# Turning the next block's rows one place later in the expert phase of a two-layer kernel

## The chip, the cores and the metric

The kernel runs on one core of a Trainium2 chip. The metric is the device time of one execution in microseconds (us). TensorE is called PE here, VectorE DVE, ScalarE ACT, GpSimd POOL and SyncE SP, as in the profile. Times are compared as medians of runs on one chip.

## What is computed

The reference runs two layers over 8 x 512 tokens of 128 features. Each layer is `x = x + s * silu(ffn(layernorm(x)))`, where `s` is an attention in layer 0 and a recurrent scan in layer 1. The change lies in the feed-forward part of layer 1, a mixture of 8 experts of which each token uses two:

```python
# L1_ffn: 8 experts, top 2, each with up to 1281 places for (token, choice) pairs
buf = jnp.zeros((E, capacity, H)).at[flat_e, slot].add(dispatched)
h = jax.nn.silu(jnp.einsum('ech,ehf->ecf', buf, w1))        # H = 128 -> F = 512
out_buf = jnp.einsum('ecf,efh->ech', h, w2)                 # 512 -> 128
pair_out = out_buf[flat_e, slot] * keep[:, None]
combined = jnp.sum(pair_out.reshape(N, K, H) * k_probs[..., None], axis=1)
```

## The kernel before

Three phases follow one another: attention, a mixture phase (layer 0's experts and layer 1's scan) and `expert_phase`, which this change touches. There, each of the 8 experts has 11 columns of 117 gathered rows, cut into three blocks of 4, 4 and 3 columns: 468, 468 and 351 tokens. That makes ALL = 24 blocks; B counts them, and B % 3 gives the size. Each block has FC = 4 groups of 128 hidden units; g = 4B + f counts the groups (96 of them), f = 0 to 3.

All engines run the same loop over g, each with its own instruction list written out in a fixed order, and they meet by semaphores. The steps, with the helper that issues each and the line of its instruction:

- `rows_turned(B)`, PE, L2187: 4 or 3 transposes turn block B's rows into `xps`, one PSUM bank that all blocks share. For B > 0 it waits until `x_low(B-1)` has read the bank.
- `x_high(B)`, ACT, L2147, and `x_low(B)`, DVE, L2245: split `xps` into two float16 parts `xh` and `xl`.
- `up(g)`, PE, L2209 to L2211: three matmuls of the float16 parts into `hps`, a ring of 4 banks. At f = 0 it waits for `x_low(B)`: `pe.wait_ge(xl_done, B + 1)`. It also waits until the bank is free, that is, for `hidl(g-4)`.
- silu(g), ACT, L2160, then `high_part(g)`, ACT, L2141. ACT issues `high_part(g-1)` after silu(g), so the high part of a group comes one iteration later, behind the next group's silu, which waits for the next `up`.
- hidl(g), DVE, L2273: the low float16 part of the hidden values; it waits for `high_part(g)`.
- `down(g)`, PE, L2220 to L2222: three matmuls into `yps`; it is issued XLAG = 4 groups behind `up` and waits for hidl(g).
- `result_out(B)`, ACT, L2153; `result_turned(B)`, PE, L2196; `result_rows(B)`, DVE, L2260 or L2256; then POOL scatters the rows by indirect DMAs, L2125, one for each column. On DVE and PE these steps for block B-2 are issued in block B at f = 1.

DVE also lifts weights of later experts (`split_weights`, L215 and L217) at f = 2 in blocks 1, 4, 7 and 10. After the last block a tail of eight pieces gathers the scattered rows, adds, multiplies and stores the output.

The preparation of block B+1 (`rows_turned`, `x_high`, `x_low`) stands inside block B on all three engines. The functions are printed here.

Of the kernel before, what the change touches and what calls it, by code (L numbers as in the profile page):

```python
# [2032 lines left out]
ALL = E1 * NB  # L2033
# [7 lines left out]
def expert_phase(nc, io, scratch, ident, pre):  # L2041
    with ExitStack() as ctx:
# [33 lines left out]
        def at(B):  # L2076
            return B // NB, B % NB, BLOCKS[B % NB][0], BLOCKS[B % NB][1]

        def cols(B):
            return slice(0, CR * at(B)[3])  # L2080
# [10 lines left out]
        @block.sync  # L2091
        def _(sp):
            for p in range(2):
                sp.wait_ge(pre.s1_out[p], 16 * PASSES)
            kept_rows(sp, scratch, kept, kept_in)
            for e in range(XBUFS, E1):
                sp.wait_ge(row_done, NB * (e - XBUFS + 1))
                for b in range(NB):
                    sp.wait_ge(put[b], put_by(b, e - XBUFS + 1))
                load_places(sp, scratch, pre, e)  # L2100
            for b in range(NB):
                sp.wait_ge(put[b], put_by(b, E1 - 1))
            both = scratch["picked"].rearrange("(k n p t) d -> n p k (t d)", k=K1, p=P, t=TILES)
            for n in range(PIECES):
                sp.dma_start(pick[n], both[n]).then_inc(pick_in[n // 2], 16)
            for b in range(NB):
                sp.wait_ge(put[b], put_by(b, E1))
            for n in range(PIECES):
                sp.dma_start(kept["last"][:, n, :], pieces(scratch["last"])[n]).then_inc(last_in[n], 16)
            for n in range(PIECES):  # L2110
                sp.wait_ge(added, n + 1)
                sp.dma_start(pieces(io["out"])[n], done[n % OUTS][:]).then_inc(out[n % OUTS], 16)
            for j in range(OUTS):
                sp.wait_ge(out[j], 16 * (PIECES // OUTS))
# [19 lines left out]
        @block.scalar  # L2134
        def _(act):
            def high_part(g):
                act.wait_ge(silu_done, g + 1)
                if g >= XRING:
                    act.wait_ge(dn_done, g - XRING + 1)
                n = cols(g // FC)  # L2140
                act.activation(hidh[:, g % XRING, n], hps[:, g % XBANKS, n], ACT.Copy, scale=WS).then_inc(hi_done, 1)  # L2141

            def x_high(B):
                act.wait_ge(xT_full, B + 1)
                if B >= 2:
                    act.wait_ge(up_done, FC * (B - 1))
                act.activation(xh[B % 2][:, cols(B)], xps[:, cols(B)], ACT.Copy).then_inc(xh_done, 1)  # L2147

            def result_out(B):
                act.wait_ge(dn_done, FC * (B + 1))  # L2150
                if B >= 2:
                    act.wait_ge(o_full, B - 1)
                act.activation(yT[B % 2][:, cols(B)], yps[:, B % 2, cols(B)], ACT.Copy).then_inc(yc_done, 1)  # L2153

            x_high(0)
            for g in range(FC * ALL):
                B, f = divmod(g, FC)
                act.wait_ge(up_done, g + 1)
                h = hps[:, g % XBANKS, cols(B)]
                act.activation(h, h, ACT.Silu, scale=1.0 / WS).then_inc(silu_done, 1)  # L2160
                if g:
                    high_part(g - 1)
                if f == 0 and B + 1 < ALL:
                    x_high(B + 1)
                if f == 3 and B:
                    result_out(B - 1)
            high_part(FC * ALL - 1)
            result_out(ALL - 1)
            for n in range(PIECES):
                act.wait_ge(sum_done, n + 1)  # L2170
                if n >= XBANKS:
                    act.wait_ge(added, n - XBANKS + 1)
                act.activation(hps[:, n % XBANKS, :], kept["last"][:, n, :], ACT.Silu).then_inc(g_done, 1)


        @block.tensor
        def _(pe):
            def rows_turned(B):
                e, b, t0, nt = at(B)
                if B == 0:  # L2180
                    pe.wait_ge(pre.first_in, 16)
                else:
                    pe.wait_ge(x_in[e % XBUFS], 16 * (e // XBUFS + 1))
                if B:
                    pe.wait_ge(xl_done, B)
                for t in range(nt):
                    op = pe.transpose(xps[:, CR * t:CR * t + CR], rows_in[e % XBUFS][:, t0 + t, 0:D], ident[0:CR, 0:CR])  # L2187
                op.then_inc(xT_full, 1)

            def result_turned(B):  # L2190
                e, b, t0, nt = at(B)
                pe.wait_ge(yc_done, B + 1)
                if B:
                    pe.wait_ge(row_done, B)
                for t in range(nt):
                    op = pe.transpose(ops[0:CR, P * t:P * t + P], yT[B % 2][:, CR * t:CR * t + CR], ident[:])  # L2196
                op.then_inc(o_full, 1)

            def up(g):
                B, f = divmod(g, FC)  # L2200
                n, u = cols(B), FC * at(B)[0] + f
                if f == 0:
                    if at(B)[1] == 0 and at(B)[0] in (4, 6):
                        pe.wait_ge(pre.wsplit, 2 * (JOBS + 2 + 2 * (at(B)[0] // 2 + 1)))
                    pe.wait_ge(xl_done, B + 1)
                if g >= XBANKS:
                    pe.wait_ge(lo_done, g - XBANKS + 1)
                dst = hps[:, g % XBANKS, n]
                pe.matmul(dst, wuh[:, u, :], xh[B % 2][:, n], start=True, stop=False)  # L2209
                pe.matmul(dst, wuh[:, u, :], xl[B % 2][:, n], start=False, stop=False)  # L2210
                pe.matmul(dst, wul[:, u, :], xh[B % 2][:, n], start=False, stop=True).then_inc(up_done, 1)  # L2211

            def down(g):
                B, f = divmod(g, FC)
                n, u, r = cols(B), FC * at(B)[0] + f, g % XRING
                pe.wait_ge(lo_done, g + 1)
                if f == 0 and B >= 2:
                    pe.wait_ge(yc_done, B - 1)
                dst = yps[:, B % 2, n]
                pe.matmul(dst, wdh[:, u, :], hidh[:, r, n], start=(f == 0), stop=False)  # L2220
                pe.matmul(dst, wdl[:, u, :], hidh[:, r, n], start=False, stop=False)  # L2221
                pe.matmul(dst, wdh[:, u, :], hidl[:, r, n], start=False, stop=(f == FC - 1)).then_inc(dn_done, 1)  # L2222

            rows_turned(0)
            for g in range(FC * ALL):
                B, f = divmod(g, FC)
                if f == 0 and B + 1 < ALL:
                    rows_turned(B + 1)
                up(g)
                if g >= XLAG:  # L2230
                    down(g - XLAG)
                if f == 1 and B >= 2:
                    result_turned(B - 2)
            result_turned(ALL - 2)
            for g in range(FC * ALL - XLAG, FC * ALL):
                down(g)
            result_turned(ALL - 1)

        @block.vector
        def _(dve):  # L2240
            def x_low(B):
                dve.wait_ge(xh_done, B + 1)
                if B >= 2:
                    dve.wait_ge(up_done, FC * (B - 1))
                dve.tensor_tensor(xl[B % 2][:, cols(B)], xps[:, cols(B)], xh[B % 2][:, cols(B)], ALU.subtract  # L2245
                                  ).then_inc(xl_done, 1)
# [17 lines left out]
            x_low(0)  # L2264
            for g in range(FC * ALL):
                B, f = divmod(g, FC)
                if f == 0 and B + 1 < ALL:
                    x_low(B + 1)
                dve.wait_ge(hi_done, g + 1)
                if g >= XRING:  # L2270
                    dve.wait_ge(dn_done, g - XRING + 1)
                n = cols(B)
                dve.scalar_tensor_tensor(hidl[:, g % XRING, n], hps[:, g % XBANKS, n], WS, hidh[:, g % XRING, n],  # L2273
                                         ALU.mult, ALU.subtract).then_inc(lo_done, 1)
                if f == 2 and B in SPLIT_IN:
                    split_weights(dve, pre, JOBS + 1 + SPLIT_IN[B])
                if f == 1 and B >= 2:
                    result_rows(B - 2)
# [91 lines left out]
```

## Time and profile before

| | |
|---|---|
| median of 3 runs | 1138.67 us (1138.65 to 1139.04) |
| profiled execution, own time | 1138.67 us |
| its span | 1136.0 us |
| PE busy over the span | 993.1 us (87%) |
| DVE busy | 877.9 us (77%) |
| ACT busy | 769.6 us (68%) |
| POOL busy | 588.0 us (52%) |
| granted TensorE clock, mean | 0.972 of full |

The busy shares are means over phases with different limits. The expert phase begins with the transposes at 973.28 us and its last `down` matmul starts at 1101.14 us; the rest of the span is the tail. Start times in the rows are counted from the start of the span. A time in brackets at a row's end is how long that engine had been idle, and behind the arrow stands what ended the idling.

### The profile page before, as it was taken

The numbers are of one execution on the slowest core, as the hardware profiler recorded it, in microseconds if no ns is written. First come the engines' busy times: TensorE is split into PE (matmuls) and PEld (weight loads), VectorE is DVE, ScalarE is ACT, GpSimd is POOL, SyncE is SP. The second block draws the span as 40 slices with busy tenths as digits, with TensorE's granted clock in tenths as the row PEclk, the third lists the DMA queues.
The fourth block names the chain that finished last, engine by engine and source line by source line (L and its number), as shares of the span: only waits on it lengthen the run. The fifth ranks groups of instructions, "written<-read, shape, count | busy, mean of one in ns | idle before, by whom it ended". The sixth has DMA issues, their size and how long they took to land. (4 is left out here: it accounts for less than half of the span.)

```text
span 1136.0 us, 18192 instructions
## 1 busy us (share of the span) xinstructions
PE 993.1 (87%) x5032; PEld 417.7 (37%) x5032; DVE 877.9 (77%) x1814; ACT 769.6 (68%) x1460; POOL 588.0 (52%) x613
## 2 busy tenths in 40 slices
PE   4598989898989899968899999999999997799970
PEld 3123333333333332213344444444444433466640
DVE  5599898999899999875867776776767778577665
ACT  1066767676767677756777787777778764688861
POOL 5513333333333322234567786869687764077775
PEclk9999999999999999998999999999999998799995
DMA  2543736040404040358986776778587723522236
GB/s 57 87 97 92 167 110 138 7 91 9 89 10 89 10 81 15 95 159 246 249 216 167 228 202 189 194 213 223 157 237 194 203 78 111 185 60 89 88 105 236
DMA packets 102372, 149.72 MB, mean 132 GB/s; under 512 B 18216, under 2 KB 72088, under 8 KB 101838
## 3 DMA queue, kind: packets, MB, share of 16 engines
q1 hardware_dynamic: 95470, 139.65, 46.7%
q0 software_dynamic: 6272, 8.94, 2.6%
q8 instruction: 36, 0.59, 0.2%
q10 hardware_dynamic: 544, 0.13, 0.2%
q14 instruction: 50, 0.41, 0.1%
HBM read 109.44 MB, written 40.04 MB: 132 GB/s over the span
## 5 line engine op out<-in xcount | busy, mean ns | idle before, releaser
L766 ACT ACTIVATE a_probs<-a_score 128x512 f32<-128x512 f32 x512 | 293.1, 597 | 125.1 <-PE a_score L847 118.5
L944 DVE TENSOR_REDUCE a_mx<-a_mxps 128x2 f32<-128x1024 f32 x256 | 306.1, 1212 | 38.3 <-PE a_mxps L838 37.6
L1558 POOL TENSOR_TENSOR m_hidl<-m_hid,m_hidh 128x512 f16<-128x512 f32 x203 | 235.4, 1170 | 100.5 <-ACT m_hidh L1621 93.6
L1627 ACT ACTIVATE m_h<-m_h 128x512 f32<-128x512 f32 (+1 forms) x264 | 153.5, 582 | 48.4 <-PE m_h L1735 46.9
L1830 DVE TENSOR_TENSOR m_hid<-m_h,p_gates 128x512 f32<-128x512 f32 x196 | 134.0, 686 | 66.6 <-ACT m_h L1627 64.1
L1621 ACT ACTIVATE m_hidh<-m_hid 128x512 f16<-128x512 f32 x203 | 126.1, 621 | 30.9 <-DVE m_hid L1830 22.9
L859 PE MATMUL a_ops<-a_probs,a_vst 128*32 128x512 f32 x1024 | 136.4, 605 | 0.8 <-ACT a_probs L766 0.8
L1713 PE MATMUL m_y<-m_hidh,p_wdh 128*128 128x512 f16 (+1 forms) x264 | 100.4, 380 | 12.3 <-POOL m_hidl L1558 11.2
L2125 POOL DMA_INDIRECT t_picked<-e_yrow,p_rows x77 | 76.8, 997 | 55.6 <-DVE e_yrow L2260 33.2
L847 PE MATMUL a_score<-a_qstack,a_kstack 128*128 128x512 f16 x256 | 96.9, 384 | 8.6 <-ACT a_probs L766 7.0
L847 PE MATMUL a_score<-p_gates,p_raw 128*128 128x512 f16 x256 | 98.6, 387 | 5.9 <-ACT a_probs L766 4.3
L642 POOL TENSOR_TENSOR a_crstd<-a_cvareps,a_neghalf 128x1 f32<-128x1 f32 x32 | 18.6, 582 | 157.5 <-DVE a_cvareps L983 143.6
L1715 PE MATMUL m_y<-m_hidl,p_wdh 128*128 128x512 f16 (+1 forms) x264 | 100.0, 379 | 0.0
L1714 PE MATMUL m_y<-m_hidh,p_wdl 128*128 128x512 f16 (+1 forms) x264 | 100.0, 379 | 0.0
L838 PE MATMUL a_mxps<-p_raw,p_gates 126*128 126x512 f16 x256 | 83.4, 410 | 18.9 <-DVE a_mx L944 11.0
L2273 DVE SCALAR_TENSOR_TENSOR e_hidl<-e_h,e_hidh 128x468 f16<-128x468 f32 (+1 forms) x96 | 57.4, 603 | 33.2 <-ACT e_hidh L2141 32.6
L838 PE MATMUL a_mxps<-a_kstack,a_qstack 126*128 126x512 f16 x256 | 76.5, 380 | 7.0 <-DVE a_mx L944 7.0
L634 POOL TENSOR_TENSOR a_ctx<-a_oT,a_rden 128x128 f32<-128x128 f32 x32 | 14.1, 439 | 122.7 <-DVE a_rden L968 122.7
L1568 POOL DMA_INDIRECT t_slots<-m_rec,m_slot x64 | 64.5, 1007 | 20.5 <-issue 11.1
L847 PEld LDWEIGHTS a_score<-a_qstack,a_kstack 128*128 128x128 f16 x256 | 24.1, 97 | 103.1 <-ACT a_probs L766 91.7
L847 PEld LDWEIGHTS a_score<-p_gates,p_raw 128*128 128x128 f16 x256 | 24.9, 97 | 99.4 <-ACT a_probs L766 87.1
L2160 ACT ACTIVATE e_h<-e_h 128x468 f32<-128x468 f32 (+1 forms) x96 | 50.2, 523 | 16.6 <-PE e_h L2211 16.4
(291 smaller groups left out, 1903.4 us busy)
## 6 DMA issues: line engine op xcount, KB each, us to landing
p_gates<-t_cw SPq DMA_DIRECT2D x256, 256.0 KB, 4.1
t_slots<-p_blank SPq DMA_DIRECT2D x8, 723.9 KB
p_rows<-t_slots SPq DMA_DIRECT2D x7, 723.9 KB
t_qparts<-a_qparts SPq DMA_DIRECT2D x32, 128.0 KB
t_picked<-p_blank SPq DMA_DIRECT2D x8, 512.0 KB
p_raw<-up SPq DMA_DIRECT2D x8, 512.0 KB, 5.6
p_raw<-down SPq DMA_DIRECT2D x8, 512.0 KB, 5.7
a_xin<-x SPq DMA_DIRECT2D x8, 256.0 KB, 3.4
```

The lines of the kernel that those rows point to most:

```text
L766: act.activation(probs[:, kt % 2, g, :], score[:, g % 2, :], ACT.Exp, scale=SCALE / (QS * QS)).then_inc(exp_done, 1)
L838: op = pe.matmul(mxps[:, j % 2, k, :], stack[0][where.p][0:ZROWS, qt, g, at, :], stack[1][where.p][0:ZROWS, :, g, at, :], start=True, stop ...
L847: pe.matmul(score[:, g % 2, :], stack[1][s.p][:, kt, g, tau, :], stack[0][s.p][:, :, g, tau, :], start=True, stop=True).then_inc(score_ful ...
L859: op = pe.matmul(ops[GT * g:GT * g + GT, :], vst[half][:, tau * NG + g, kt, :], probs[:, kt % 2, g, :], start=(kt == 0), stop=(kt == KT - ...
L944: dve.tensor_reduce(mx[ahead % 2][:, j // 2, g:g + 2], mxps[:, j % 2, :, :], AX.X, ALU.max).then_inc(mx_done, 1)
L1558: pool.tensor_tensor(hidl[0:r0, k % r, :], hid[0:r0, k % r, :], hidh[0:r0, k % r, :], ALU.subtract).then_inc(lo_done[0], 1)
L1621: act.activation(hidh[0:r0, k % r, :], gated, ACT.Copy).then_inc(hi_done, 1)
L1627: act.activation(h, h, ACT.Silu, scale=1.0 / WS).then_inc(silu_done, 1)
L1713: pe.matmul(yps[:], wdh[n][0:r0, q, :], hidh[0:r0, r, :], start=(q == 0), stop=False)
L1714: pe.matmul(yps[:], wdl[n][0:r0, q, :], hidh[0:r0, r, :], start=False, stop=False)
L1715: pe.matmul(yps[:], wdh[n][0:r0, q, :], hidl[0:r0, r, :], start=False, stop=(q == NQ[n] - 1)).then_inc(dn_done, 1)
L1830: dve.tensor_tensor(gated, h, gates[:, q % (SLOTS * GROUP), :], ALU.mult).then_inc(mul_done, 1)
```

## The change

The three steps that prepare block B+1 are moved, each on its own engine. On PE, `rows_turned(B+1)` goes from ahead of `up(4B)` to behind `down(4B-4)`. On ACT, `x_high(B+1)` goes from iteration f = 0 to f = 1, with one more silu and one more high part ahead of it. On DVE, `x_low(B+1)` goes from ahead of hidl(4B) to behind hidl(4B+1). Nothing is added or removed.

```diff
@@ scalar
                 if g:
                     high_part(g - 1)
-                if f == 0 and B + 1 < ALL:
+                if f == 1 and B + 1 < ALL:
                     x_high(B + 1)
@@ tensor
                 B, f = divmod(g, FC)
-                if f == 0 and B + 1 < ALL:
-                    rows_turned(B + 1)
                 up(g)
                 if g >= XLAG:
                     down(g - XLAG)
+                if f == 0 and B + 1 < ALL:
+                    rows_turned(B + 1)
                 if f == 1 and B >= 2:
                     result_turned(B - 2)
@@ vector
                 B, f = divmod(g, FC)
-                if f == 0 and B + 1 < ALL:
-                    x_low(B + 1)
                 dve.wait_ge(hi_done, g + 1)
                 if g >= XRING:
                     dve.wait_ge(dn_done, g - XRING + 1)
                 n = cols(B)
                 dve.scalar_tensor_tensor(hidl[:, g % XRING, n], hps[:, g % XBANKS, n], WS, hidh[:, g % XRING, n],
                                          ALU.mult, ALU.subtract).then_inc(lo_done, 1)
+                if f == 1 and B + 1 < ALL:
+                    x_low(B + 1)
                 if f == 2 and B in SPLIT_IN:
                     split_weights(dve, pre, JOBS + 1 + SPLIT_IN[B])
```

## Rows read from the trace of the kernel before

**Rows 1.** Busy time by engine in stretches: stretch, its length, each engine's busy us, clock

```profile
986.08:1093.28 107.20, 107.20 (x656) 67.08 (x654) 77.64 (x133) 94.76 (x210) 72.75 (x73) 1.00 0.25 73
935.00:940.00 5.00, 3.69 (x21) 2.39 (x20) 4.43 (x19) 2.19 (x4) 1.26 (x2) 1.00 0.18 52
955.00:960.00 5.00, 1.69 (x8) 1.13 (x8) 4.69 (x17) 0.00 (x0) 4.72 (x7) 0.86 0.34 108
```

**Rows 2.** Timeline, PE, blocks 9 to 11 (468, 468, 351 tokens): start, length, instruction

```profile
1021.42 0.57 PE L2187 MATMUL e_x<-ident,p_rows 117*128 117x117 f32 x4
...
1021.82 0.36 PE L2209 MATMUL e_h<-e_xh,p_wuh 128*128 128x468 f16 x1
...
1024.34 0.36 PE L2209 MATMUL e_h<-e_xh,p_wuh 128*128 128x468 f16 x1
...
1026.42 0.47 PE L2187 MATMUL e_x<-ident,p_rows 117*128 117x117 f32 x3
...
1026.72 0.36 PE L2209 MATMUL e_h<-e_xh,p_wuh 128*128 128x468 f16 x1
...
1029.42 0.36 PE L2209 MATMUL e_h<-e_xh,p_wuh 128*128 128x468 f16 x1
...
1032.19 0.32 PE L2209 MATMUL e_h<-e_xh,p_wuh 128*128 128x351 f16 x1
...
1034.71 0.31 PE L2209 MATMUL e_h<-e_xh,p_wuh 128*128 128x351 f16 x1
```

**Rows 3.** Timeline, ACT and DVE, of the same blocks

```profile
1024.02 0.65 DVE L2245 TENSOR_TENSOR e_xl<-e_x,e_xh 128x468 f16<-128x468 f32 x1
...
1025.13 0.55 ACT L2160 ACTIVATE e_h<-e_h 128x468 f32<-128x468 f32 x1 [0.22 <-PE e_h L2211]
...
1025.59 0.56 ACT L2141 ACTIVATE e_hidh<-e_h 128x468 f16<-128x468 f32 x1
...
1026.18 0.65 DVE L2273 SCALAR_TENSOR_TENSOR e_hidl<-e_h,e_hidh 128x468 f16<-128x468 f32 x1 [0.59 <-ACT e_hidh L2141]
...
1029.13 0.52 DVE L2245 TENSOR_TENSOR e_xl<-e_x,e_xh 128x351 f16<-128x351 f32 x1
```

**Rows 4.** Timeline, DVE instructions issued back to back, while PE is in block 2

```profile
988.75 0.64 DVE L2273 SCALAR_TENSOR_TENSOR e_hidl<-e_h,e_hidh 128x468 f16<-128x468 f32 x1
...
989.31 0.63 DVE L2245 TENSOR_TENSOR e_xl<-e_x,e_xh 128x468 f16<-128x468 f32 x1
...
989.86 0.94 DVE L2273 SCALAR_TENSOR_TENSOR e_hidl<-e_h,e_hidh 128x351 f16<-128x351 f32 x2
```

**Rows 5.** Timeline, one group of a 351-token block (block 23)

```profile
1095.80 0.31 PE L2209 MATMUL e_h<-e_xh,p_wuh 128*128 128x351 f16 x1
...
1096.44 0.45 ACT L2160 ACTIVATE e_h<-e_h 128x351 f32<-128x351 f32 x1 [0.53 <-PE e_h L2211]
...
1096.80 0.46 ACT L2141 ACTIVATE e_hidh<-e_h 128x351 f16<-128x351 f32 x1
```

**Rows 6.** Timeline, start of the expert phase, to the first matmul of up(4)

```profile
974.92 0.65 DVE L2245 TENSOR_TENSOR e_xl<-e_x,e_xh 128x468 f16<-128x468 f32 x1 [4.53 <-ACT e_xh L2147]
...
975.72 1.01 PE L2187 MATMUL e_x<-ident,p_rows 117*128 117x117 f32 x4 [1.42 <-DVE e_xl L2245]
...
976.52 0.60 PE L2209 MATMUL e_h<-e_xh,p_wuh 128*128 128x468 f16 x1
...
977.93 0.55 ACT L2160 ACTIVATE e_h<-e_h 128x468 f32<-128x468 f32 x1 [3.04 <-PE e_h L2211]
...
980.94 0.36 PE L2209 MATMUL e_h<-e_xh,p_wuh 128*128 128x468 f16 x1 [0.31 <-DVE e_hidl L2273]
```

**Rows 7.** Timeline, end of the phase: up(92), and the first and second scatter of `last`

```profile
1093.28 0.31 PE L2209 MATMUL e_h<-e_xh,p_wuh 128*128 128x351 f16 x1
...
1099.68 0.99 POOL L2125 DMA_INDIRECT t_last<-e_yrow,p_rows  x1 [1.16 <-DVE e_yrow L2256]
...
1100.98 0.99 POOL L2125 DMA_INDIRECT t_last<-e_yrow,p_rows  x1 [0.30 <-issue]
```

## The prediction

> **What bounds the kernel now.** I read the views from coarse to fine. The first was busy time by engine in stretches, to find what limits the expert phase. From 986.08 to 1093.28 us PE is busy 107.20 of 107.20 us at the full clock, while ACT, the next, is busy 94.76 [rows 1]. So blocks 2 to 22 are paced by PE alone, with no idle time that a new order could remove. Whatever comes late for PE there is paid in full. Then I read the timeline of three neighbouring blocks, to see how far ahead of its use block B+1 is prepared. In block 9 `x_low(10)` ends at 1024.02 + 0.65 = 1024.67, and `up(40)`, which waits for it, starts at 1026.72: a slack of 2.05 us [rows 2, 3]. Last I read the start of the phase, where PE does wait, and its end.
>
> **Part 1, PE: the transposes move behind `up` and `down`.** The same instructions are issued, so PE's work in a block does not change. Four transposes take 1021.82 - 1021.42 = 0.40 us of PE's list and three take 1026.72 - 1026.42 = 0.30 [rows 2]. What moves is the slack. Without them ahead of `up(40)`, this would be ready to start at 1026.42 rather than 1026.72. And `rows_turned(B+1)` now lies between `up(4B)` and `up(4B+2)`. The start of `up(4B)` to the start of `up(4B+2)` was 1024.34 - 1021.82 = 2.52 us in block 9 (468 tokens, first of its expert), 1029.42 - 1026.72 = 2.70 in block 10 (468) and 1034.71 - 1032.19 = 2.52 in block 11 (351) [rows 2]. With 4, 3 and 4 transposes in it, it becomes 2.92, 3.00 and 2.92. From the same rows come the parts: 1024.34 to 1026.42 is two groups of 468 tokens and two of 351, 2.08 us; block 10's 2.70 is four of 468 and three result transposes, block 9's 2.52 the 2.08 and four result transposes, 0.44. So three take 0.33, a group of three matmuls 0.59 at 468 tokens and 0.45 at 351.
>
> **Part 2, ACT: `x_high(B+1)` one iteration later.** It costs ACT no work. Its place is behind `high_part(4B)`, ahead of silu(4B+2). From start to start ACT takes 1025.59 - 1025.13 = 0.46 us for an instruction of 468 tokens [rows 3]. In block 9's order silu(37) can start at 0.59 + 0.45 + 0.40 + 0.79 = 2.23 us after `up(36)`: one `up`, one `down` of the 351-token block before, four transposes, and the 0.79 from an `up` to its silu. After silu, high part and `x_high`, 3 x 0.46 us, ACT is free at 3.61, and silu(38) can't start before 2.92 + 0.79 = 3.71. So `x_high` still fits ahead of silu(38); its cover is 0.1 us, and what it would exceed would be added to each block.
>
> **Part 3, DVE: `x_low(B+1)` behind hidl(4B+1).** This is the part that costs. DVE works its list in order, and hidl(4B+1) waits for `high_part(4B+1)`. ACT issues that behind silu(4B+2), which waits for `up(4B+2)`. So `x_low(B+1)` now hangs on `up(4B+2)`, and `up(4B+4)` hangs on `x_low(B+1)`. For a 468-token block followed by another the chain, from the start of `up(4B+2)`, is:
>
> - to silu: 1025.13 - 1024.34 = 0.79 [rows 2, 3]
> - to the high part: 0.46; to hidl: 1026.18 - 1025.59 = 0.59 [rows 3]
> - hidl to an `x_low` right behind it: 989.31 - 988.75 = 0.56 [rows 4]
> - `x_low` itself 0.65, and from its end to PE's first instruction 975.72 - (974.92 + 0.65) = 0.15 [rows 6]
>
> The sum is 3.20 us. PE's own work in that time is two `up` and two `down`: from 1024.34 to 1026.42, 2.08 us [rows 2]. So PE stands still for 3.20 - 2.08 = 1.12 us in each such block. There is no room to catch up: `up(4B+4)` starts the next block's clock, and its transposes, and thus its chain, come after it. The wait repeats in every block. Queued behind the waiting `up` are `down(4B)`, the next transposes and everything after them.
>
> Block 10's kind is followed by a 351-token `x_low`, 0.52 rather than 0.65 [rows 3]: 3.07. In block 11's kind the group has 351 tokens: 0.64 to silu, 0.36 to the high part, 0.46 + 0.03 to hidl [rows 5], then to `x_low` what two hidl back to back show, 0.94 less the 0.52 of one instruction of that size, 0.42 [rows 3, 4], then 0.65 and 0.15: 2.71.
>
> The period of a block is the stretch of part 1 and the chain of part 3: 2.92 + 3.20 = 6.12, 3.00 + 3.07 = 6.07 and 2.92 + 2.71 = 5.63, in sum 17.82 us for an expert.
>
> **The sum, from `up(4)` to `up(92)`.** Before: 1093.28 - 980.94 = 112.34 us [rows 6, 7]. After: block 1 has no result to turn (0.33 us less than 3.00), so 2.67 + 3.07 = 5.74; blocks 2 to 22 are seven of each kind, 7 x 17.82 = 124.74. Together 130.48, that is +18.1 us.
>
> **The start.** `up(0)` starts when `x_low(0)` is in, at 975.72 in place of 976.52 [rows 6], a gain of 0.80. But the transposes come next (0.80 at the low clock), so `up(1)` starts where it did, about 977.69 (three steps of 0.39 behind 976.52). silu(1) follows 977.93 - 976.52 = 1.41 later at 979.10; then ACT issues high(0), `x_high(1)`, silu(2) and high(1), 4 x 0.46 to the start of the last: 980.94. Then 0.59 + 0.56 + 0.65 + 0.15 = 1.95 brings `up(4)` to 982.89, where it was 980.94: +1.95 us.
>
> **The end.** Nothing moves behind block 22. From `up(92)` the order is the same, and the scatter of the last plane waits for the row that DVE makes at the same distance [rows 7]. An indirect DMA takes POOL 1.30 us from start to start, four take 5.2, which is below the shortest new period of 5.63: POOL has no queue of its own at the end. I take 0 (bounds -0.5, if POOL's queue is shorter, and +0.5).
>
> **Sum:** +18.1 + 1.95 + 0 = +20.1 us. The profiled execution took 1138.67 us, which is also the median: 1138.67 + 20.1 = 1158.8 us.
>
> **The clock.** In the new order PE would idle 12 to 18% of the time in pieces of about 1.1, 0.7 and 0.64 us. Where PE was busy 3.69 of 5.00 us the granted clock was 1.00; where it was busy only 1.69 of 5.00 the mean was 0.86, so there it fell to the lower of its levels, 1.2 GHz [rows 1]. The new order leaves PE with less idle time than the row that kept its clock. At the start PE would stand from about 980.3 to 982.9, 2.5 us, after some 4.6 us of work; that lies between the two rows. I take no fall. If the clock fell there, block 1 would pay: its 2.67 us of work up to `up(6)` would take 2.67 more, and a silu would follow its `up` 1.41 us later rather than 0.79 [rows 6], in sum 3.3 us.
>
> The Trainium skill ("TensorE: Matmul & The Clock Gate", section "A second HAM failure mode: psum-queue depth-cycling") tells of a kernel whose PE idled briefly but often between groups of matmuls and lost throughput as the clock fell and rose again. It speaks against this change; the row at 3.69 of 5.00 us and 1.00 does not bear it out. By it the time would be that of rival 2.
>
> **Rivals.**
>
> 1. *Not slower: `x_low` is not late.* If hidl(4B+1) didn't stand in front, `x_low` would follow `x_high`, which starts some 3.15 us into the block and would be in before 4.99 (2.92 + 2.08), and PE would stay saturated. The most it could give is the 0.80 us by which `up(0)` starts earlier: 1137.9 to 1138.7 us. It decides if the chain of part 3 is under 2.08 us. Against it: its terms are all rows, and the shortest chain is 2.71.
> 2. *The clock falls in the stalls.* At 1.2 GHz PE's 112 us of this stretch would double. With a tenth of it at the low level the loss is some 11 us beyond the forecast, 1170 us; with all of it over 1250. It decides if stalls of 0.6 to 1.1 us in each 6 us are enough to lower the clock; the row at 3.69 of 5.00 speaks against it.
> 3. *The stalls cost about half*, because the chain gets shorter once PE is no longer ahead, or because only blocks of 468 tokens wait. With 0.5 us a block over 22 blocks and the start: 1138.67 + 11 + 2 = 1151 us. For it: no row shows DVE waiting in just this order. Against it: the terms were taken where ACT and DVE had been idle and waiting already [rows 3, 5].
> 4. *ACT or DVE gets in the way as well*: `x_high` has 0.1 us of cover, and `split_weights` now comes nearer to the next chain in four blocks. Another 0.2 us in each of 22 blocks is +4.4: 1163 us. It is in my range.
>
> **Chances and range.** Forecast, with rival 4 in its upper part: 0.85. Rival 1: 0.04. Rival 2: 0.04. Rival 3: 0.07. Bounds of the forecast: 0.2 us less or more in each of 22 blocks gives 1154.4 to 1163.2; the clock at the start up to 3.3 more. The range is 1153 to 1165. For faster, same and slower, within 0.2% is no change, about what a measurement of this kernel can tell: faster 0.01, same 0.04, slower 0.95.
>
> **What would show it.** Right: PE's first matmul of `up(4B+4)` preceded by idle time of about 1.1, 0.7 and 0.6 us in the three kinds of block, released by DVE's `x_low` (L2245), 22 times, some 18 us in all, with the expert's three blocks 17.8 us long in place of 15.4; `x_low` right behind hidl(4B+1); up(4) at about 982.9; clock 1.00; the tail unchanged behind `up(92)`. Wrong: no such wait (rival 1), a clock below 1.00 after 983 us (rival 2), stalls only in some blocks (rival 3), or PE idle time ended by ACT. I would be wrong most easily in the lengths of the hand-overs, which I add up from single rows.

## The result, and the profile after

The change made the kernel slower: 1158.7 us (median of 4 runs, 1157.5 to 1160.23) against 1138.66 (1137.35 to 1139.04, 4 runs), a ratio of 1.0171 [1.0155, 1.0186] (the 95% interval, here and behind each ratio below). The forecast was 1158.8.

The profile was taken twice. The first profile of the changed kernel, whose stretches, columns as in [rows 1], follow, is from an execution with a span of 1165.0 us. Seven other executions of it had spans of 1154.1 to 1158.5 us, so this one is not typical in all its parts.

```profile
span 1165.0 us, 18192 instructions
...
985.33:1121.81 136.48, 118.13 (x686) 69.14 (x686) 80.62 (x139) 101.53 (x220) 73.57 (x74) 0.99 0.22 68
985.70:989.10 3.40, 3.40 (x13) 1.72 (x11) 0.77 (x2) 1.01 (x2) 0.00 (x0) 0.50 1.05 392
```

The first stretch is `up(4)` to `up(92)`: 136.48 us, where [rows 6, 7] have 112.34 and the forecast had 130.48. PE is busy for 118.13 of it, no longer all the time as in [rows 1]. In the second stretch, just behind `up(4)`, the granted clock is 0.50, the 1.2 GHz level: block 1 took 7.42 us there.

From the waits of this kernel, 960 to 1130 us (us in total, times, longest):

```profile
PE e_h L2209 <- DVE e_xl L2245: 18.1, 21, 2.1
```

The row counts 21 waits, those ahead of `up(0)` and `up(4)` among them. Three more, ahead of the first `up` of blocks 12, 13 and 18, the view puts under issue, so PE stands idle ahead of every one of the 22 blocks, as foreseen. The rest of the excess over 130.48 is in six blocks of 351 tokens. Three of them took 6.95, 6.92 and 6.96 us, three more 6.25, 6.22 and 6.18. One group of block 14, the fourth of the six, in the same kernel's timeline:

```profile
1068.60 0.31 PE L2209 MATMUL e_h<-e_xh,p_wuh 128*128 128x351 f16 x1
...
1069.86 0.45 ACT L2160 ACTIVATE e_h<-e_h 128x351 f32<-128x351 f32 x1 [1.14 <-PE e_h L2211]
```

Here silu starts 1.26 us behind its `up`, where [rows 5] show 0.64, and the trace shows nothing between the two that would hold it. The second profile of the same program (e4 below) doesn't have this: its six blocks take 5.56 to 5.61 us, 33.47 in sum. The difference, 39.48 - 33.47 = 6.0 us, belongs to that one execution, and its cause stays open. I therefore read the change from the second profile. Its stretches and its waits (960 to 1130 us):

```profile
span 1154.4 us, 18192 instructions
...
983.34:1112.15 128.81, 116.46 (x685) 68.33 (x685) 80.34 (x139) 101.60 (x220) 73.42 (x74) 1.00 0.23 72
985.70:989.10 3.40, 2.86 (x16) 1.21 (x14) 1.91 (x5) 3.32 (x8) 0.00 (x0) 1.00 0.79 289
```

```profile
PEld e_h L2209 <- DVE e_xl L2245: 23.8, 22, 2.2
...
PE e_h L2209 <- DVE e_xl L2245: 14.2, 22, 1.4
```

Beside [rows 1] PE is 116.46 us busy in 128.81 and the clock is 1.00 throughout. All 22 blocks wait (the row's 22 waits are those of `up(0)`, `up(4)` and 20 of the blocks; the other two, blocks 12 and 18, stand under issue), and PE's weight loads (PEld) wait in the same places: the first matmul of `up(4B+4)` can't even be loaded. The times counted for PE start at the modelled end of the matmul ahead, so the loss is read better from start to start. The timeline of PE, ACT and DVE over blocks 9 to 11 of this second profile, against [rows 2, 3]:

```profile
1029.80 0.37 PE L2209 MATMUL e_h<-e_xh,p_wuh 128*128 128x468 f16 x1 [0.39 <-DVE e_xl L2245]
...
1030.85 0.57 PE L2187 MATMUL e_x<-ident,p_rows 117*128 117x117 f32 x4
...
1032.73 0.36 PE L2209 MATMUL e_h<-e_xh,p_wuh 128*128 128x468 f16 x1
...
1032.95 0.57 ACT L2147 ACTIVATE e_xh<-e_x 128x468 f16<-128x468 f32 x1
1033.53 0.55 ACT L2160 ACTIVATE e_h<-e_h 128x468 f32<-128x468 f32 x1
1033.98 0.56 ACT L2141 ACTIVATE e_hidh<-e_h 128x468 f16<-128x468 f32 x1
...
1034.57 0.64 DVE L2271 SCALAR_TENSOR_TENSOR e_hidl<-e_h,e_hidh 128x468 f16<-128x468 f32 x1 [0.83 <-ACT e_hidh L2141]
1035.13 0.64 DVE L2245 TENSOR_TENSOR e_xl<-e_x,e_xh 128x468 f16<-128x468 f32 x1
...
1035.83 0.37 PE L2209 MATMUL e_h<-e_xh,p_wuh 128*128 128x468 f16 x1 [0.85 <-DVE e_xl L2245]
...
1041.81 0.32 PE L2209 MATMUL e_h<-e_xh,p_wuh 128*128 128x351 f16 x1 [0.44 <-DVE e_xl L2245]
```

The stretch `up(36)` to `up(38)` is 1032.73 - 1029.80 = 2.93 us. Then comes the chain: silu of `up(38)` 0.80 behind it, high part 0.45, hidl 0.59, `x_low(10)` 0.56, its own 0.64, and 0.06 from its end to `up(40)`: 3.10. PE had 2.08 us of work in that time [rows 2], so it stood for 1.02. Block 9 takes 6.03 us, where it took 4.90; 0.10 of that is only one more transpose inside its bounds (four in place of three). The three blocks of an expert take 6.02, 5.99 and 5.56 (in some 5.61), in sum 17.57 where it was 15.37 before.

The start and the end in the same second profile, against [rows 6] and [rows 7]:

```profile
975.62 0.65 DVE L2245 TENSOR_TENSOR e_xl<-e_x,e_xh 128x468 f16<-128x468 f32 x1 [4.53 <-ACT e_xh L2147]
...
976.33 0.57 PE L2209 MATMUL e_h<-e_xh,p_wuh 128*128 128x468 f16 x1 [1.33 <-DVE e_xl L2245]
...
982.65 0.63 DVE L2245 TENSOR_TENSOR e_xl<-e_x,e_xh 128x468 f16<-128x468 f32 x1
...
983.34 0.37 PE L2209 MATMUL e_h<-e_xh,p_wuh 128*128 128x468 f16 x1 [1.37 <-DVE e_xl L2245]
...
1112.15 0.32 PE L2209 MATMUL e_h<-e_xh,p_wuh 128*128 128x351 f16 x1 [0.44 <-DVE e_xl L2245]
...
1118.57 0.98 POOL L2125 DMA_INDIRECT t_last<-e_yrow,p_rows  x1 [1.60 <-DVE e_yrow L2256]
```

The whole difference of the two spans, 1154.4 - 1136.0 = 18.4 us, is then accounted for. Where `x_low(0)` frees PE the phase is 976.33 - 975.72 = 0.61 later, which is in nothing that the change touches: `x_low(0)` starts between 974.70 and 977.61 us in the ten profiles. `up(4)` comes 7.01 us behind that point in place of 5.22: +1.79. The 22 blocks take 128.81 in place of 112.34: +16.47. From `up(92)` to the end it is 42.25 in place of 42.72: -0.47. The first scatter of the last plane starts 6.42 us behind `up(92)`, where [rows 7] have 6.40.

These terms hold for two single executions. Their own times, 1156.25 and 1138.67 us, are 17.6 apart, since a span leaves out 1.9 us of the one and 2.7 of the other. The medians are 20.0 us apart above and 18.8 in e4, and the four runs of the median above reach from 1157.5 to 1160.23.

### The profile page after: what moved, and what is told of

Its sections match the earlier page's. It is cut to its first block and busy times, and to the rows that moved or that the text cites. A ratio compares the mean times of both kernels' runs of the same rounds, so it can differ in the third digit from the quotient of the medians.

```text
span 1165.0 us, 18192 instructions
## 1 busy us (share of the span) xinstructions
PE 999.9 (86%) x5032; PEld 417.6 (36%) x5032; DVE 877.3 (75%) x1814; ACT 772.1 (66%) x1460; POOL 587.8 (50%) x613
```

## The experiments

In e1 to e4 the kernel before ran beside on the same chip at 1138.84 us (13 runs), in e5 to e8, on another chip, at 1138.44 (25 runs). Each diff is against the changed kernel, except for e2 and e7.

**e1: `x_low(B+1)` ahead of hidl(4B+1) instead of behind it**

```
                 B, f = divmod(g, FC)
+                if f == 1 and B + 1 < ALL:
+                    x_low(B + 1)
                 dve.wait_ge(hi_done, g + 1)
...
-                if f == 1 and B + 1 < ALL:
-                    x_low(B + 1)
```

> The changed kernel with one edit: on DVE, x_low(B+1) stands at f = 1 ahead of hidl(4B+1) rather than behind it. Theory (the wait is the chain up(4B+2), silu, high(4B+1), hidl(4B+1), x_low, up(4B+4)): without hidl in front, x_low follows x_high, about 3.7 us into a block of 468 tokens, and is in at about 4.5 where PE is ready at 5.0. No waits of PE on x_low after the start, expert period 15.4 us as before, +0.5 us at the start: 1138.5 to 1139.5 us. Rival (the later transposes on PE or the later x_high on ACT cost something themselves): part of the 20 us stays, over 1143 us.

Measured: 1138.65 us (10 runs), ratio 0.9997 [0.9987, 1.0006]. A stretch of this kernel, and its timeline over block 10:

```profile
988.86:1096.47 107.61, 107.61 (x659) 67.44 (x658) 77.78 (x134) 95.45 (x211) 72.47 (x73) 1.00 0.25 73
```

```profile
1032.79 0.47 ACT L2147 ACTIVATE e_xh<-e_x 128x351 f16<-128x351 f32 x1
...
1033.50 0.52 DVE L2245 TENSOR_TENSOR e_xl<-e_x,e_xh 128x351 f16<-128x351 f32 x1
...
1034.98 0.31 PE L2209 MATMUL e_h<-e_xh,p_wuh 128*128 128x351 f16 x1
```

PE is saturated again. `x_low(11)` ends at 1034.02, 0.96 us ahead of its use, although PE's and ACT's parts of the change are still in. (It doesn't follow `x_high` alone, as the theory has it: hidl(4B) still stands in front of it.) One place in DVE's list decides the whole loss: what costs is the wait of hidl(4B+1) in front, not the later transposes or the later `x_high`. ACT's part was never run alone; here it costs nothing together with PE's. This is rival 1's premise, made true by hand.

**e2: the kernel before, with DVE's part of the change alone** (diff against the kernel before)

```
-                if f == 0 and B + 1 < ALL:
-                    x_low(B + 1)
                 dve.wait_ge(hi_done, g + 1)
...
+                if f == 1 and B + 1 < ALL:
+                    x_low(B + 1)
```

> The kernel before with the DVE move alone: x_low(B+1) behind hidl(4B+1); PE and ACT as before. Theory: the same chain sets the end, and the transposes of block B+2, which need the shared bank, now follow x_low(B+1) ahead of up(4B+4), so an expert's three blocks take 17.6 us in place of 15.4 and the whole 1157 to 1160 us, as slow as the full change. PE would be seen waiting at the transposes (L2187) rather than at up (L2209). Rival (all three moves share the cost): clearly under 1155 us.

Measured: 1159.23 us (4 runs), ratio 1.0187 [1.0169, 1.0205]. Of its waits and of its timeline behind block 10's hidl:

```profile
PE e_x L2187 <- DVE e_xl L2245: 16.3, 23, 1.4
```

```profile
1034.97 0.64 DVE L2245 TENSOR_TENSOR e_xl<-e_x,e_xh 128x468 f16<-128x468 f32 x1
...
1035.75 0.49 PE L2187 MATMUL e_x<-ident,p_rows 117*128 117x117 f32 x3 [0.94 <-DVE e_xl L2245]
...
1036.08 0.36 PE L2209 MATMUL e_h<-e_xh,p_wuh 128*128 128x468 f16 x1
```

DVE's move alone costs all of it. The wait now ends in front of the transposes, which reuse the tile that `x_low` reads, so that 1036.08 - 1035.75 = 0.33 us of transposes stand between the hand-over and `up`. An expert takes 17.88 us, 0.31 more than with the whole change (17.6 was expected): what PE's part of the change does is to take the transposes out of the chain, and that is worth at most a microsecond or two (the intervals of e2 and e4 overlap).

**e7: the kernel before, with PE's part alone** (diff against the kernel before)

```
-                if f == 0 and B + 1 < ALL:
-                    rows_turned(B + 1)
                 up(g)
                 if g >= XLAG:
                     down(g - XLAG)
+                if f == 0 and B + 1 < ALL:
+                    rows_turned(B + 1)
```

> The kernel before with the PE move alone: the transposes of block B+1 behind up(4B) and down(4B-4). Theory: x_low keeps its place, x_high waits at most some tenths for the later transposes, and nothing on the path moves: 1138 to 1139.5 us. Rival (the later transposes delay ACT, which has only 0.2 to 0.4 us of idle time in a group): 1141 us or more.

Measured: 1139.04 us (10 runs), ratio 1.0002 [0.9991, 1.0014]. A stretch of it:

```profile
986.00:1093.90 107.90, 107.90 (x662) 67.64 (x659) 78.34 (x134) 94.81 (x211) 72.52 (x73) 1.00 0.25 75
```

PE has no idle time: the transposes may stand in either place, at no cost and with no gain.

**e5: `x_low(B+1)` behind the first hidl of a block, hidl(4B)**

```
-                if f == 1 and B + 1 < ALL:
+                if f == 0 and B + 1 < ALL:
                     x_low(B + 1)
```

> The changed kernel with x_low(B+1) on DVE one group earlier, behind hidl(4B) rather than hidl(4B+1). Theory: hidl(4B) waits for the high part that ACT issues behind silu(4B+1), some 2.7 us into the block, so x_low ends at about 4.4 to 4.5 us, ahead of the 5.0 at which PE is ready. No waits on it in the steady blocks, expert period 15.4 us, 1138 to 1140 us. The cost by place is then a threshold: nothing, +19, +49 us for the places behind hidl(4B), hidl(4B+1), hidl(4B+2). Rival (each group of delay costs its share): some 1145 us or more.

Measured: 1139.76 us (10 runs), ratio 1.001 [0.9998, 1.0022]. A stretch, and the timeline of one block:

```profile
987.00:1095.00 108.00, 108.00 (x661) 67.73 (x660) 78.22 (x134) 95.89 (x211) 72.45 (x73) 1.00 0.25 74
```

```profile
1023.14 0.36 PE L2209 MATMUL e_h<-e_xh,p_wuh 128*128 128x468 f16 x1
...
1026.98 0.63 DVE L2245 TENSOR_TENSOR e_xl<-e_x,e_xh 128x468 f16<-128x468 f32 x1
...
1028.14 0.36 PE L2209 MATMUL e_h<-e_xh,p_wuh 128*128 128x468 f16 x1
```

Here `x_low` hangs on a wait too, but on one that ends an `up` earlier. `x_low(10)` ends at 1027.61, 4.47 us into block 9, and is used by `up(40)` at 1028.14, 0.53 us later, and the steady part costs nothing.

This is not a second experiment beside e1. At f = 0 nothing stands in DVE's list between hidl(4B) and the wait for hidl(4B+1), so "ahead of hidl(4B+1)" and "behind hidl(4B)" are the same place, and e1 and e5 issue the same instructions in the same order on every engine. e5 repeats e1 on another chip, with the same outcome. In both, `x_low(10)` starts 0.56 us behind hidl(36).

**e3: `x_low(B+1)` behind hidl(4B+2), one step later than in the change**

```
-                if f == 1 and B + 1 < ALL:
+                if f == 2 and B + 1 < ALL:
                     x_low(B + 1)
```

> The changed kernel with x_low(B+1) one group later still, behind hidl(4B+2). Theory: the chain now starts at up(4B+3), which starts 1.04, 1.19 and 1.04 us after up(4B+2) in the three kinds of block. The expert period grows from 17.6 to about 20.9 us, and the whole by 22 times about 1.1, that is 24 us more than the change: 1180 to 1185 us. Rival (the change's wait has slack or another cause, such as the clock): under 1172 us, or far over 1190 if the longer stalls lower the clock.

Measured: 1187.85 us (4 runs), ratio 1.0426 [1.0408, 1.0443]. Its stretches and its waits (960 to 1130 us):

```profile
1094.50:1097.90 3.40, 3.40 (x12) 1.93 (x11) 0.65 (x1) 1.85 (x5) 2.79 (x3) 0.50 0.19 52
1000.00:1090.00 90.00, 68.33 (x407) 40.52 (x405) 49.32 (x84) 59.55 (x129) 48.77 (x48) 1.00 0.19 58
...
985.00:992.00 7.00, 5.80 (x17) 2.70 (x18) 2.23 (x4) 2.38 (x5) 0.00 (x0) 0.52 0.81 296
```

```profile
PE e_h L2209 <- DVE e_xl L2245: 35.1, 20, 3.2
```

An expert takes 6.60 + 7.17 + 7.17 = 20.94 us, as the chain gives when it hangs on `up(4B+3)` and PE has one group less to do meanwhile. The total is above what was expected, and the clock is why: it fell to 0.50 twice. Block 1 took 9.73 us (985 to 992 at 0.52) and block 16 8.85 (1094.50 to 1097.90 at 0.50), where others of their kind take 7.17 (block 1, with no result to turn, would take some 6.9). By this estimate the falls cost the profiled execution 4.5 us, and without them its 1188.71 us would be about 1184.2, inside the expectation. Whether the other three runs had both falls is not known. PE had been idle ahead of both, 3.24 us ahead of the first. Ahead of the second it had waited 2.00 us; it had waited the same 2.00 in the blocks that start at 1009.70 and 1030.64, in which the clock stayed. PE's timeline around the second fall:

```profile
1093.50 0.37 PE L2209 MATMUL e_h<-e_xh,p_wuh 128*128 128x468 f16 x1 [2.00 <-DVE e_xl L2245]
...
1095.45 0.60 PE L2209 MATMUL e_h<-e_xh,p_wuh 128*128 128x468 f16 x1
...
1098.19 0.36 PE L2209 MATMUL e_h<-e_xh,p_wuh 128*128 128x468 f16 x1
```

The matmul of 468 tokens shows 0.60 us at 1095.45 and 0.36 again at 1098.19.

**e6: high_part(4B+1) issued at once, without waiting for silu(4B+2)**

```
-                if g:
+                if g and f != 2:
                     high_part(g - 1)
-                if f == 1 and B + 1 < ALL:
-                    x_high(B + 1)
+                if f == 1:
+                    high_part(g)
+                    if B + 1 < ALL:
+                        x_high(B + 1)
```

> The changed kernel, with the chain cut at ACT: at f = 1, high_part(4B+1) is issued right behind high_part(4B) and ahead of x_high(B+1), rather than behind silu(4B+2). DVE and PE as in the change. Theory: x_low(B+1) no longer hangs on up(4B+2) and is in at about 5.0, 4.9 and 4.4 us in the three kinds of block, where PE is ready at 5.0, 5.4 and 5.0. Waits of at most 0.1 us are left: 1139 to 1141 us. Rival (the wait is one of DVE's order alone, whatever ACT does): 1155 us or more.

Measured: 1141.27 us (10 runs), ratio 1.0022 [1.001, 1.0033]. `x_low` stands where the change put it, behind hidl(4B+1); what is cut is the link of ACT's list to `up(4B+2)`. `x_high(B+1)` comes one ACT instruction later for it. A stretch of it, and one block (its lines are two further down, L2211 is `up`, L2247 `x_low`):

```profile
984.00:1095.00 111.00, 110.78 (x670) 67.49 (x668) 77.95 (x135) 95.25 (x214) 72.56 (x72) 1.00 0.26 81
```

```profile
1024.16 0.37 PE L2211 MATMUL e_h<-e_xh,p_wuh 128*128 128x468 f16 x1
...
1025.61 0.36 PE L2211 MATMUL e_h<-e_xh,p_wuh 128*128 128x468 f16 x1
...
1028.57 0.64 DVE L2247 TENSOR_TENSOR e_xl<-e_x,e_xh 128x468 f16<-128x468 f32 x1
...
1029.26 0.37 PE L2211 MATMUL e_h<-e_xh,p_wuh 128*128 128x468 f16 x1
```

The chain now hangs on `up(4B+1)`: 1029.26 - 1025.61 = 3.65 us, and it is just too long, for the block takes 5.10 rather than 5.00. So of 18.8 us all but 2.8 (1141.27 - 1138.44, a little above what was expected) were the link from `up(4B+2)` over ACT's in-order list. In the profile `up(4)` to `up(92)` takes 114.25 us, 1.91 more than before, and `up(4)` comes 6.19 us into the phase in place of 5.22. This shows the chain as the prediction names it, link by link, and that it is length against PE's work that decides.

**e8: the change, with block 0 in the order of before on all three engines**

```
-                if f == 1 and B + 1 < ALL:
+                if f == min(B, 1) and B + 1 < ALL:
                     x_high(B + 1)
...
+                if g == 0:
+                    rows_turned(1)
                 up(g)
                 if g >= XLAG:
                     down(g - XLAG)
-                if f == 0 and B + 1 < ALL:
+                if f == 0 and 0 < B < ALL - 1:
                     rows_turned(B + 1)
...
+                if g == 0:
+                    x_low(1)
                 dve.wait_ge(hi_done, g + 1)
...
-                if f == 1 and B + 1 < ALL:
+                if f == 1 and 0 < B < ALL - 1:
                     x_low(B + 1)
```

> The changed kernel, but with block 0 in the old order on all three engines; blocks 1 to 22 as in the change. Theory: up(4) comes 4.4 us after up(0) as before, and PE has no idle stretch of over 2 us at the start in which its clock can fall. The steady waits stay. That gives back 1.8 us against an execution of the change without the fall, and 1.7 us more against one with it: 1155 to 1157 us, and no stretch at the low clock behind 983 us. Rival (the start is not part of the loss): as the change, 1157.5 to 1159 us.

Measured: 1154.73 us (4 runs), ratio 1.0137 [1.011, 1.0163]. Its stretches:

```profile
981.62:986.00 4.38, 4.38 (x24) 2.39 (x25) 2.58 (x4) 4.15 (x10) 0.00 (x0) 1.00 1.06 391
981.62:1110.43 128.81, 116.45 (x686) 68.44 (x686) 81.21 (x140) 102.65 (x223) 73.45 (x74) 1.00 0.25 78
```

`up(4)` to `up(92)` takes 128.81 us, the same as in the second profile of the change. Only the start differs. From the end of `x_low(0)` to `up(4)` it is 981.62 - 976.25 = 5.37 us, as in the kernel before, in place of 983.34 - 976.27 = 7.07: the start is worth 1.7 us. (From `up(0)`, 4.42 and 7.01, can't be compared, since in e8 the transposes stand ahead of `up(0)`.) PE waits 0.26 us ahead of `up(4)` rather than 1.37. The time against the kernel before is +16.3 us rather than +18.8, a little below what was expected, and the rival's 1157.5 is excluded. The 0.8 us that the medians differ by beyond the 1.7 is within their intervals; executions of the change in which the clock falls may be part of it, which is not shown. Steady stalls and start add up as separate terms.

**e4: the changed kernel again**

> The changed kernel again, unchanged. In its first profile the blocks of 351 tokens behind the first expert took 6.2 to 6.95 us where 5.56 was seen once, some 6 us in all, and that execution was 7 us longer than the median of the timed runs. If that belongs to the one execution, this profile shows 5.6 us for these blocks and a span of 1154 to 1158 us. If it belongs to the kernel, it recurs in the same blocks. Time 1157 to 1160 us either way.

Measured: 1157.65 us (4 runs), ratio 1.0168 [1.0151, 1.0185]. Its profile is the second one shown above. It settles two questions. The 6.0 us of the first profile in blocks of 351 tokens are not the change's. And the fall of the clock behind `up(4)` comes in some executions and not in others: 0.50 from 985.70 to 989.10 in the first profile, 1.00 in the same stretch in the second.

## Why the prediction was right, and where it missed

- **The bound.** Right: PE sets the pace, and what comes late for it is paid in full. e1, e5 and e7 each keep `x_low` in time, and each keeps PE at 100% and the time within 0.2% of before (e1 and e5 are one order of instructions). The slack of 2.05 us in the kernel before is too large by 0.30: the transposes at 1026.42 wait for `x_low(10)` as well [rows 2], so it was 1.75. Nothing in the sum rests on it.
- **PE's part.** The stretch `up(4B)` to `up(4B+2)` was put at 2.92 us for block 9 and is 2.93. That the transposes cost nothing by their place is shown by e7.
- **ACT's part.** The cover of `x_high` was put at 0.1 us. It starts at 1032.95, and with the 0.46 of an instruction ACT is free at 1033.41, 0.12 ahead of silu(38) at 1033.53. The cover held.
- **DVE's part.** The chain is the predicted one: e2 shows that DVE's move alone brings the loss, e1 that its place behind the wait does, e6 that the link to `up(4B+2)` over ACT's list does, and e3 that one step further costs one step more. Its length was put at 3.20 us and is 3.10. The mis-sized term is the hand-over from `x_low` to PE: 0.15 us, taken from the start of the phase, where the instruction that PE starts behind it is a transpose [rows 6]. In the change it is an `up`, and the hand-over is 0.06 (1035.83 - 1035.77). What differs is the instruction and not the clock: e2, where transposes follow `x_low`, has 1035.75 - 1035.61 = 0.14 at the full clock, and the start of the second profile, where `up` follows it, has 976.33 - 976.27 = 0.06 with PE's matmuls 0.39 us apart, at the low clock. The other links measured 0.80, 0.45, 0.59, 0.56 and 0.64, against 0.79, 0.46, 0.59, 0.56 and 0.65. The stalls are 1.02, 0.61 and 0.57 us rather than 1.12, 0.70 and 0.64.
- **The sum over the 22 blocks.** 17.57 us for an expert rather than 17.82, and 128.81 us rather than 130.48: +16.47, not +18.1. That is an overestimate of 1.67 us, which the hand-over (22 x 0.09 = 2.0) covers.
- **The start.** `up(4)` came 7.01 us into the phase, put at 7.17: +1.79, not +1.95. The hand-over is 0.09 of that; the rest is spread over the other links.
- **The end.** Put at 0 with -0.5 as a bound; it is -0.47 in the second profile and 1165.0 - 1121.81 = 43.19, so +0.47, in the first. That is the spread between executions: over the ten profiles `up(92)` to the end takes 41.93 to 43.3 us, with both ends of that range in kernels that cost nothing (e1 and e7). The shorter queue that the bound named is not needed, since the first scatter of the last plane follows a wait for DVE's row both before and after.
- **The clock.** "I take no fall" holds in the second profile and fails in the first, where block 1 took 7.42 us rather than 5.76: 1.66 us, half of the 3.3 that the prediction priced, since only 3.40 us ran at the low level and the silu of `up(6)` was no longer late. (PE's idle share is 11 to 18% by the prediction's own terms, not 12 to 18.) In the kernel that the Trainium skill tells of ("TensorE: Matmul & The Clock Gate", section "A second HAM failure mode: psum-queue depth-cycling") short idle pieces between groups of matmuls made the clock fall and rise again and again. The trace of the change does not agree in the steady part, at 1.00 with PE busy 116.46 of 128.81 us, and in e3, with longer stalls, the clock fell twice.
- **The total.** Summed by the second profile the change costs 18.4 us, 1.7 less than the 20.1 forecast. The median of 1158.7 is nearer to the forecast than these terms are. The same program measured again in e4 has 1157.65 us and costs 18.8. So the agreement to 0.1 us is in part luck: the terms are 1.7 us too large, and what the timed executions had beside them came in on the other side. The phase's later start (0.61 us in the profile) is one such thing, the clock's fall in some executions may be another. How often the clock falls in the timed runs can't be seen from their times or from their mean clocks, 0.969 to 0.973 for the change and 0.970 to 0.974 for the kernel before, and stays open.
- **The rivals.** Rival 1 (not late) fell in every profile of the change, and e1 and e5 show where it would be true. Rival 2 (the clock falls in the stalls) fell; what is left of it is the fall at the start. Rival 3 (half the price) fell: all 22 blocks wait, and the three kinds of stall have 87 to 91% of the price. Rival 4 (ACT or DVE in the way as well) had no part in the second profile.

## What to carry to other kernels

An instruction in an in-order list inherits the wait of every instruction in front of it. So follow a moved step through to the event at which that wait ends, add the links up to the consumer, and compare the sum with the work that the busiest engine has in that time. Below it the place is free; above it the difference is paid in every round: here 0 us ahead of or behind the first hidl, 19 behind the second and 49 behind the third (some 4.5 of them the clock's falls). The five links read from rows of the same pairs of instructions add up to 3.05 us and measured 3.04. The one read from another pair, DVE to a transpose and not DVE to `up`, was the one that missed.

## What the runs showed of the hardware beside this

- The granted clock can differ between two executions of one program, with nothing in the program to tell them apart. `up(4)` came 7.01 us behind `up(0)` in both profiles of the change. In the first, PE's matmuls had gone over from 0.39 us apart to 0.20 before they stopped, and PE stood idle for 2.12 us; the clock then fell to 0.50. In the second they were 0.39 apart to the last, so that PE was at work longer, stood for 1.37 us, and went on at 1.00. The rows around that wait of the first profile:

```profile
982.65 0.36 PE L2210 MATMUL e_h<-e_xl,p_wuh 128*128 128x468 f16 x1
982.85 0.36 PE L2211 MATMUL e_h<-e_xh,p_wul 128*128 128x468 f16 x1
985.33 0.37 PE L2209 MATMUL e_h<-e_xh,p_wuh 128*128 128x468 f16 x1 [2.12 <-DVE e_xl L2245]
```

  and of the second, whose wait is the 1.37 shown above:

```profile
981.37 0.60 PE L2211 MATMUL e_h<-e_xh,p_wul 128*128 128x468 f16 x1
```

- Ahead of `up(4)` PE stood idle for 1.15 us in e1, 1.37 in the second profile of the change and 1.51 in e6, and the clock was 1.00 behind each; it stood for 2.12 in the first profile and 3.24 in e3, and the clock was 0.50 behind both.
- In e3 it stayed at 1.00 from 1000 to 1090 us, with PE busy 68.33 of 90.00 and waits of 1.43 to 2.00 us in each block, and then fell once, at 1094.50, for 3.40 us. This fall and the one in the first profile of the change cost 1.7 us each.
- In one execution the silus of six blocks came 0.6 to 1.4 us later behind their `up` than the 0.65 in the others, with no wait in the trace that explains it, 6.0 us in all. It was seen once in 2 profiles of the change and in none of the 8 profiles of the other kernels, and is not explained. A second profile of the same kernel kept it from being read as an effect of the change.
- From the end of DVE's instruction to the PE instruction that waited for it, it is 0.05 or 0.06 us where that is an `up` matmul and 0.14 or 0.15 where it is a float32 transpose, in the kernel before, the changed kernel and e2, at either level of the clock. (In two blocks of the change, 12 and 18, it is 0.10 or 0.11 for `up`, which there waits for one more semaphore.)
